# Expert halves of 88 + 88, transposes side by side, and the weighted sums on VectorE alone

## Chip, cores and metric

The kernel runs on one core of one Trainium2 chip. The metric is the device time of one execution in microseconds (us). A core has TensorE (PE: matrix multiplications and transposes, with PEld for its weight loads), VectorE (DVE), ScalarE (ACT), GpSimd (POOL) and SyncE (SP), which here only issues transfers.

## What is computed

The input is 4 x 1024 tokens of width 256. Six residual blocks follow each other, each on the layer-normalized input; the fourth and the sixth are the mixture of experts that this change touches, and the fifth is the "memory" layer between them:

```
x = x + 0.5 * L0_ffn(norm(x))        # dense + LoRA experts
x = x + L0_attn(norm(x))             # causal attention, 16 heads
x = x + 0.5 * L0_ffn(norm(x))
x = x + 0.5 * L1_ffn(norm(x))        # shared expert + 4 of 16 routed experts
x = x + L1_attn(norm(x))             # gated memory: a decayed scan along the tokens
x = x + 0.5 * L1_ffn(norm(x))

def L1_ffn(x):                       # D = 256, H = 176, 16 experts
    scores = sigmoid(x @ gate_w.T) + gate_b
    weights, indices = top_k(scores, 4); weights /= weights.sum(-1)
    shared = (silu(x @ w1_shared) * (x @ w3_shared)) @ w2_shared
    routed = sum over the 4 chosen e of  weights_e * (silu((x @ w1[e]) * (x @ w3[e])) @ w2[e])
    return shared + routed
```

## The kernel before

All tokens stay in SBUF as X: 32 tiles of 128 tokens. Each program stage is a block in which every engine has its own list of instructions, and semaphores order them. Loops are written with some turns unrolled and the rest in a hardware loop.

**One mixture of experts (`moe`)** has these stages. (1) `expert_tiles` with the shared expert over the 32 tiles of X, which also writes the normalized tiles to DRAM (`xhat`). (2) `route` on VectorE. (3) `invert_and_split`, which makes the lists of rows for each expert and cuts all expert weights into a high and a low part. (4) `expert_tiles` with the routed experts over 144 slot tiles: each holds 128 (token, choice) pairs of one expert; GpSimd gathers its rows from `xhat` and scatters its results to `y_rows` by indirect DMA.

**`expert_tiles`** is a software pipeline, and each engine runs its `step` once per tile. In step i TensorE does four things: the two transposes of the tile's rows (`ps_x`, L1025), six matmuls of tile i-1 into `ps_h` (L1035: for both halves of the input width the terms hi x hi, lo x hi, hi x lo), two transposes of the hidden values of tile i-2 (`ps_t`, L1049), and six matmuls of tile i-3 into `ps_y` (L1059). The hidden width of 176 is cut by `HK = (128, 48)`, so three of the six `ps_y` matmuls contract over 128 partitions and three over 48; `hid` is padded to 256 columns with zeros. ScalarE rounds the transposed values to the high part (L908, L924) and applies SiLU (L916, L934); VectorE makes the low parts (L964, L986), the product (L982) and takes the result out of PSUM (L995 for routed tiles, L1000 for the shared ones); for shared tiles it also makes the normalized rows (L146) and copies the router's logits (L980).

**GpSimd in the routed stage** issues in step i the gather of tile i (L1099), which waits until VectorE has read the buffer of tile i-4, and the scatter of tile i - `SCATTER_LAG` = i-6 (L1106). At the start seven gathers come before the first scatter; at the end six scatters follow the last gather.

**`Combine`** then adds to each tile of X its 4 rows of `y_rows`, weighted with `shares`. A group is 4 tiles. SyncE loads a group (4 transfers of 512 KB, L1351) once the whole group before it in that buffer has been used; there are two buffers. VectorE adds the first tiles of a group with 4 SCALAR_TENSOR_TENSOR each (L1388); GpSimd adds the last `pool_tiles` tiles with 4 TENSOR_TENSOR each (L1368 to L1372). After the first mixture this runs inside `smear`, the memory layer, with `pool_tiles=2`, and VectorE waits for GpSimd in `finish_group` before it takes the statistics (L76). After the second mixture it runs in `combine_and_store` with `pool_tiles=1`, and ScalarE stores each finished group of 512 KB (L1422).

In **`smear`** a turn of VectorE holds: the sums of group n, one half of the memory of group n-2 (L1550, L1558, L1565), the statistics of group n, in odd turns the normalization factors of a batch (L128 to L140), the normalization of group n-1 (L152), the other half of the memory, and for group n-3 the residual addition (L1593) with its statistics.

## Time and profile before

| | |
|---|---|
| runs shown | 2185.5, 2187.11 and 2187.86 us, median 2187.11 us |
| the profiled execution | 2185.36 us, its span 2183.6 us |
| TensorE busy | 1690.3 us (77%) |
| VectorE busy | 1533.9 us (70%) |
| GpSimd busy | 924.9 us (42%) |
| ScalarE busy | 804.1 us (37%) |
| mean granted TensorE clock | 0.888 of full |

The stages that the change touches, by the timeline: the shared experts from 639 to 724 us and from about 1473 to 1558 us, the routed experts from 866 to 1252 us and from 1701 to 2087 us, the memory layer with the first weighted sums from 1261 to 1465 us, and the last weighted sums with the store from 2095 us to the end. The shares of busy time above are averages over stages with different limits, so the rows below are taken per stage.

### The profile page before, as it was taken

To read this page: it belongs to the slowest core of one execution; us is meant where nothing else is said; L and a number is where in the kernel's file an instruction comes from. 1 tells how busy PE (TensorE), PEld (TensorE's weight loads), DVE (VectorE), ACT (ScalarE), POOL (GpSimd) and SP (SyncE) were. 2 spreads that over 40 slices of the span, in tenths; PEclk is the share of its full clock that TensorE was granted. 3 is DMA by queue.
4 is the path that set the end of the run, shared out by engine and by line. 5 is a ranking of instruction groups with operands and counts; after the bars stand their busy time and mean duration, and the time that the engine had idled before them with its cause. 6 is when DMAs were issued, how large, how long until landed. Compare 5 with 4: busy or idle time off the path is not lost. (4 is left out here: it accounts for less than half of the span.)

```text
span 2183.6 us, 42505 instructions
## 1 busy us (share of the span) xinstructions
PE 1690.3 (77%) x10500; PEld 1277.1 (58%) x10501; DVE 1533.9 (70%) x4258; ACT 804.1 (37%) x1873; POOL 924.9 (42%) x1018
## 2 busy tenths in 40 slices
PE   3978999997879337999999808779527899999910
PEld 3866333336868225888888704448415788888810
DVE  5754777776667898666666568867799566666658
ACT  1134555552124140555555402124240455555500
POOL 0001444432000081677777663300071577777734
PEclk9988999998889659999999958899758999999965
DMA  3046333320011140233333243101050233333356
GB/s 108 1 134 234 88 87 87 87 58 0 1 42 53 34 132 10 94 103 97 101 101 98 89 173 110 44 25 56 22 148 11 75 101 96 103 101 96 102 191 212
DMA packets 99568, 191.38 MB, mean 88 GB/s; under 512 B 21068, under 2 KB 55980, under 8 KB 99500
## 3 DMA queue, kind: packets, MB, share of 16 engines
q1 hardware_dynamic: 66408, 109.94, 16.0%
q0 software_dynamic: 27648, 75.53, 11.0%
q10 hardware_dynamic: 5456, 5.25, 0.7%
q8 instruction: 24, 0.39, 0.1%
q14 instruction: 32, 0.26, 0.0%
HBM read 123.53 MB, written 67.11 MB: 87 GB/s over the span
## 5 line engine op out<-in xcount | busy, mean ns | idle before, releaser
L1099 POOL DMA_INDIRECT moe_routed_rows<-xhat,moe_routed_column x288 | 280.2, 973 | 200.7 <-DVE moe_routed_column L940 113.8
L1106 POOL DMA_INDIRECT y_rows<-moe_y,moe_routed_y_column x288 | 285.5, 991 | 112.9 <-issue 96.5
L1283 POOL TENSOR_TENSOR moe_w_lo<-moe_invert_raw,moe_w_hi 128x352 f32 (+5 forms) x128 | 104.3, 851 | 431.0 <-ACT moe_w_hi L1273 431.0
L1323 PE MATMUL moe_invert_ps_inv<-moe_invert_of,moe_invert_at 128*128 128x144 f32 x512 | 113.9, 356 | 132.7 <-DVE moe_invert_of L1298 128.2
L1059 PE MATMUL moe_routed_ps_y<-moe_w_hi,moe_routed_hT_hi 128*128 x576 | 215.4, 374 | 0.3
L964 DVE TENSOR_TENSOR moe_routed_xT_lo<-moe_routed_ps_x,moe_routed_xT_hi 128x256 fp32r<-128x256 f32 x288 | 122.4, 425 | 130.0 <-ACT moe_routed_xT_hi L908 129.7
L1035 PE MATMUL moe_routed_ps_h<-moe_w_hi,moe_routed_xT_hi 128*128 x576 | 213.5, 371 | 0.1
L908 ACT CAST moe_routed_xT_hi<-moe_routed_ps_x 128x256 fp32r<-128x256 f32 x288 | 107.4, 373 | 276.4 <-PE moe_routed_ps_x L1025 275.5
L604 ACT ACTIVATE at_w<-at_s 128x1024 f32<-128x1024 f32 x192 | 155.7, 812 | 125.8 <-PE at_s L664 122.1
L982 DVE TENSOR_TENSOR moe_routed_hid_in<-moe_routed_first,moe_routed_ps_h 128x176 f32<-128x176 f32 x288 | 97.4, 338 | 129.4 <-ACT moe_routed_first L916 129.4
L1035 PE MATMUL moe_routed_ps_h<-moe_w_hi,moe_routed_xT_lo 128*128 x576 | 187.8, 326 | 0.0
L1035 PE MATMUL moe_routed_ps_h<-moe_w_lo,moe_routed_xT_hi 128*128 x576 | 187.6, 326 | 0.0
L1323 PEld LDWEIGHTS moe_invert_ps_inv<-moe_invert_of,moe_invert_at 128*128 128x128 f32 x512 | 83.9, 224 | 164.1 <-DVE moe_invert_of L1298 163.5
L683 PE MATMUL at_o<-at_w,at_v 128*32 128x512 f32 (+3 forms) x1536 | 166.3, 506 | 0.0
L1025 PE MATMUL moe_routed_ps_x<-ident,moe_routed_rows 128*128 128x128 f32 x576 | 127.3, 303 | 45.6 <-issue 31.4
L1059 PE MATMUL moe_routed_ps_y<-moe_w_hi,moe_routed_hT_lo 128*128 x576 | 160.7, 279 | 0.0
L1059 PE MATMUL moe_routed_ps_y<-moe_w_lo,moe_routed_hT_hi 128*128 x576 | 160.5, 279 | 0.0
L916 ACT ACTIVATE moe_routed_first<-moe_routed_ps_h 128x176 f32<-128x176 f32 x288 | 91.6, 318 | 171.5 <-PE moe_routed_ps_h L1035 171.5
L640 DVE SCALAR_TENSOR_TENSOR at_w<-at_s,at_mask 128x1024 f32<-128x1024 f32 (+3 forms) x128 | 104.5, 824 | 60.3 <-PE at_s L664 49.6
L995 DVE COPY moe_y<-moe_routed_ps_y 128x256 f32<-128x256 f32 x288 | 122.3, 425 | 16.4 <-PE moe_routed_ps_y L1059 1.6
L1298 DVE TENSOR_SCALAR moe_invert_of<-moe_y 128x144 f32<-128x144 f32 x256 | 131.7, 556 | 0.0
L1059 PEld LDWEIGHTS moe_routed_ps_y<-moe_w_hi,moe_routed_hT_hi 128*128 128x128 f32 x576 | 107.1, 186 | 39.1 <-issue 0.7
(263 smaller groups left out, 4202.0 us busy)
## 6 DMA issues: line engine op xcount, KB each, us to landing
parts<-pr_parts SPq DMA_DIRECT2D x16, 1024.0 KB, 6.0
sm_sm_combine_rows<-y_rows SPq DMA_DIRECT2D x32, 512.0 KB, 5.9
...
moe_routed_rows<-xhat,moe_routed_column POOLq DMA_INDIRECT x288
```

Of the source, the lines that this page charges most:

```text
L604: nc.scalar.activation(w[n % W_BUFS][:, :, c:], ps_s[n % S_SLOTS][:, :, c:], ACT.Relu).then_inc(w_ready[0], 1)
L683: last = nc.tensor.matmul(ps_o[qb][32 * j:32 * (j + 1), c:], v[p][:, kt, j * 2 * HD:(j + 1) * 2 * HD], w[n % W_BUFS][:, j % 2, c:], start= ...
L908: nc.scalar.copy(xT_hi[p % 2][:, :, :], ps_x[p % 2][:, 0:DIM].rearrange("p (k t) -> p k t", k=KD)).then_inc(xT_hi_ready, 1)
L964: nc.vector.tensor_tensor(xT_lo[q][:, :, :], ps_x[q][:, 0:DIM].rearrange("p (k t) -> p k t", k=KD), xT_hi[q][:, :, :].bitcast(F32), ALU.su ...
L995: nc.vector.tensor_copy(y[qn][:, :], ps_y[q][:, 0:DIM]).then_inc(y_ready, 1)
L1025: last = nc.tensor.transpose(ps_x[p % 2][:, k * P:(k + 1) * P], rows[p][:, k * P:(k + 1) * P], ident)
L1035: last = nc.tensor.matmul(ps_h[q][:, 0:cols], a[q][:, k, :], w13_of(b, k, expert), start=(m == 0), stop=(m == len(terms) - 1))
L1059: last = nc.tensor.matmul(ps_y[q][:, 0:DIM], a[q][0:HK[k], k, :], w2_of(b, k, expert), start=(m == 0), stop=(m == len(terms) - 1))
L1099: nc.gpsimd.indirect_dma_start(out=rows[p][:, :], out_offset=None, in_=source[:, :], in_offset=bass.IndirectOffsetOnAxis(ap=column[p][:, 0 ...
L1106: nc.gpsimd.indirect_dma_start(out=routed["out"][:, :], out_offset=bass.IndirectOffsetOnAxis(ap=y_column[q][:, 0:1], axis=0), in_=y[q][:, ...
L1298: last = nc.vector.tensor_scalar(of[q][:, k, :], iota_slot, high[:, 2 * q + k, bass.ds(t, 1)], pair_no[:, 2 * q + k, bass.ds(t, 1)], ALU.i ...
L1323: last = nc.tensor.matmul(ps_inv[:, :], at[q][:, k, :], of[q][:, k, :], start=(isinstance(n, int) and n == 0 and k == 0), stop=(k == 1), s ...
```

## The change

It does four things. (a) `HK` becomes (88, 88), the hidden values are no longer padded, and the zeroing goes. (b) In `expert_tiles` the transposes of the hidden values move next to those of the rows, one tile later (tile i-3), the `ps_y` matmuls go to tile i-4, and the work of ScalarE and VectorE on them moves with them; the pipeline is one step deeper. (c) `SCATTER_LAG` becomes 8. (d) `Combine` has no GpSimd part; VectorE adds all four tiles of a group in two halves of two tiles. SyncE reloads a half when it has been used, the statistics are taken per half, and the last stage stores halves of 256 KB.

```diff
-HK = (P, HID - P)
+HK = (HID // 2, HID // 2)
-SCATTER_LAG = 6
+SCATTER_LAG = 8
...
-        hid = [sb(f"hid{p}", [P, 2 * P]) for p in range(2)]
-        hT_hi, hT_lo = ([sb(f"hT_{n}{p}", [P, 2, P], F32R) for p in range(2)] for n in ("hi", "lo"))
+        hid = [sb(f"hid{p}", [P, HID]) for p in range(2)]
+        hT_hi, hT_lo = ([sb(f"hT_{n}{p}", [HK[0], 2, P], F32R) for p in range(2)] for n in ("hi", "lo"))
...
             # TensorE's step, after the transposes of the rows of tile i
+                    if live(i - 3, count):
+                        n, q = i - 3, (p - 3) % 2
+                        if routed:
+                            pe.wait_ge(hid_ready, n + 1)
+                        else:
+                            pe.wait_ge(prod_ready, n + 1)
+                        if some(n - 1):
+                            pe.wait_ge(hT_lo_ready, n - 1)
+                        for k in range(2):
+                            last = nc.tensor.transpose(ps_t[q][0:HK[k], k * P:(k + 1) * P],
+                                                       hid[q][:, k * HK[0]:k * HK[0] + HK[k]], ident)
+                        last.then_inc(h_turned, 1)
                     if live(i - 1, count):
...
-                    if live(i - 2, count):
...
-                            last = nc.tensor.transpose(ps_t[q][:, k * P:(k + 1) * P], hid[q][:, k * P:(k + 1) * P], ident)
-                        last.then_inc(h_turned, 1)
-                    if live(i - 3, count):
-                        n, q = i - 3, (p - 3) % 2
-                        expert = expert_of[p - 3] if routed else None
+                    if live(i - 4, count):
+                        n, q = i - 4, (p - 4) % 2
+                        expert = expert_of[p - 4] if routed else None
                         pe.wait_ge(hT_lo_ready, n + 1)
...
     def load(self, sp):
         def step(u, p):
-            if some(u):
-                sp.wait_ge(self.rows_added[p], u)
             for j in range(GT):
+                if some(u) and j % 2 == 0:
+                    sp.wait_ge(self.rows_used[p][j // 2], u)
                 sp.dma_start(self.rows[p][:, j], self.source[bass.ds(GT * (2 * u + p) + j, 1)].rearrange(
...
-    def add_last_tiles(self, pool):
...
-    def add_tiles(self, dve, chain, u, p, tiles):
+    def add_half(self, dve, chain, u, p, h):
 
+        tiles = (2 * h, 2 * h + 1)
         for j in tiles:
             dve.wait_ge(self.rows_loaded[p][j], 16 * (u + 1))
         for k in range(TOP_K):
...
-                chain.link(last, wait=(j == tiles[-1]))
-
-    def finish_group(self, dve, u, p):
-
-        dve.wait_ge(self.last_added, 2 * u + p + 1)
+                if k < TOP_K - 1:
+                    chain.link(last, wait=(j == tiles[-1]))
+        last.then_inc(self.rows_used[p][h], 1)
...
             def _(act):
                 def step(u, p):
-                    g = 2 * u + p
-                    act.wait_ge(combine.rows_added[p], u + 1)
-                    act.dma_start(out[bass.ds(GTOK * g, GTOK), :].rearrange("(j p) d -> p j d", p=P),
-                                  X[:, bass.ds(GT * g, GT), :]).then_inc(x_stored, 16)
+                    t = GT * (2 * u + p)
+                    for h in range(2):
+                        act.wait_ge(combine.rows_used[p][h], u + 1)
+                        act.dma_start(out[bass.ds(P * (t + 2 * h), 2 * P), :].rearrange("(j p) d -> p j d", p=P),
+                                      X[:, bass.ds(t + 2 * h, 2), :]).then_inc(x_stored, 16)
...
                     if live(n, GROUPS):
-                        adds.item(n)
-                        combine.add_tiles(dve, adds, u, p, combine.tiles)
+                        for h in range(2):
+                            adds.item(2 * n + h)
+                            combine.add_half(dve, adds, u, p, h)
+                            if h == 1:
+                                combine.finish_half(dve, u, p, 0)
```

What stands in a row on TensorE in the loop of the shared experts, before: the end of one step and the start of the next (`ps_x` transposed rows, `ps_h` first matmuls, `ps_t` transposed hidden values, `ps_y` second matmuls).

```order
L1035 MATMUL moe_shared_ps_h<-moe_ws_lo,moe_shared_xT_hi 128x368
L1049 MATMUL moe_shared_ps_t<-ident,moe_shared_hid 128x128 x2
L1059 MATMUL moe_shared_ps_y<-moe_ws_hi,moe_shared_hT_hi 128x256
L1059 MATMUL moe_shared_ps_y<-moe_ws_hi,moe_shared_hT_lo 128x256
L1059 MATMUL moe_shared_ps_y<-moe_ws_lo,moe_shared_hT_hi 128x256
L1059 MATMUL moe_shared_ps_y<-moe_ws_hi,moe_shared_hT_hi 128x256
L1059 MATMUL moe_shared_ps_y<-moe_ws_hi,moe_shared_hT_lo 128x256
L1059 MATMUL moe_shared_ps_y<-moe_ws_lo,moe_shared_hT_hi 128x256
L1025 MATMUL moe_shared_ps_x<-ident,moe_shared_rows 128x128 x2
L1035 MATMUL moe_shared_ps_h<-moe_ws_hi,moe_shared_xT_hi 128x368
```

And with the change:

```order
L1050 MATMUL moe_shared_ps_y<-moe_ws_hi,moe_shared_hT_lo 128x256
L1050 MATMUL moe_shared_ps_y<-moe_ws_lo,moe_shared_hT_hi 128x256
L1017 MATMUL moe_shared_ps_x<-ident,moe_shared_rows 128x128 x2
L1028 MATMUL moe_shared_ps_t<-ident,moe_shared_hid 88x128 x2
L1039 MATMUL moe_shared_ps_h<-moe_ws_hi,moe_shared_xT_hi 128x368
L1039 MATMUL moe_shared_ps_h<-moe_ws_hi,moe_shared_xT_lo 128x368
L1039 MATMUL moe_shared_ps_h<-moe_ws_lo,moe_shared_xT_hi 128x368
L1039 MATMUL moe_shared_ps_h<-moe_ws_hi,moe_shared_xT_hi 128x368
L1039 MATMUL moe_shared_ps_h<-moe_ws_hi,moe_shared_xT_lo 128x368
L1039 MATMUL moe_shared_ps_h<-moe_ws_lo,moe_shared_xT_hi 128x368
L1050 MATMUL moe_shared_ps_y<-moe_ws_hi,moe_shared_hT_hi 128x256
```

The four transposes now stand in a row, and the `ps_y` matmuls follow the `ps_h` matmuls directly; the number of instructions is the same.

VectorE in the memory layer, third turn, before (`X<-...combine_rows` are the weighted sums):

```order
L152 TENSOR_SCALAR sm_xn<-X,mean,rstd 128x256 x4
L1388 SCALAR_TENSOR_TENSOR X<-sm_sm_combine_rows,shares,X 128x256 x8
L1550 SCALAR_TENSOR_TENSOR sm_store<-sm_ps_v,sm_gate 128x512
L1558 SCALAR_TENSOR_TENSOR sm_kept<-sm_decay,sm_store 128x512
L1565 SCALAR_TENSOR_TENSOR sm_load<-sm_kept,sm_que 128x512
L76 BN_STATS stats<-X 128x6 x4
L152 TENSOR_SCALAR sm_xn<-X,mean,rstd 128x256 x4
```

And with the change:

```order
L152 TENSOR_SCALAR sm_xn<-X,mean,rstd 128x256 x4
L1358 SCALAR_TENSOR_TENSOR X<-sm_sm_combine_rows,shares,X 128x256 x16
L1371 BN_STATS stats<-X 128x6 x2
L1516 SCALAR_TENSOR_TENSOR sm_store<-sm_ps_v,sm_gate 128x512
L1524 SCALAR_TENSOR_TENSOR sm_kept<-sm_decay,sm_store 128x512
L1531 SCALAR_TENSOR_TENSOR sm_load<-sm_kept,sm_que 128x512
L1371 BN_STATS stats<-X 128x6 x2
L152 TENSOR_SCALAR sm_xn<-X,mean,rstd 128x256 x4
```

VectorE has 16 sums per turn instead of 8, and the statistics of the first half stand ahead of the memory.

## Rows read from the trace of the kernel before

**Rows 1.** busy us (instructions) of each engine in four stretches, granted clock, DMA share, GB/s
```profile
640.00:724.00 84.00, 83.07 (x510) 72.94 (x509) 58.77 (x190) 33.27 (x97) 0.00 (x0) 0.96 0.15 50
900.00:1000.00 100.00, 96.45 (x624) 84.35 (x622) 66.00 (x233) 52.50 (x156) 75.90 (x78) 1.00 0.32 101
1266.70:1430.40 163.70, 102.32 (x288) 54.62 (x288) 143.46 (x257) 25.55 (x33) 78.57 (x64) 0.79 0.27 99
2120.00:2125.00 5.00, 0.00 (x0) 0.00 (x0) 2.33 (x4) 0.00 (x0) 1.33 (x1) 0.50 1.03 407
```

**Rows 2.** timeline of TensorE, one step of the shared experts: start us, us, instruction
```profile
671.04 0.44 PE L1025 MATMUL moe_shared_ps_x<-ident,moe_shared_rows 128*128 128x128 f32 x2
671.23 0.41 PE L1035 MATMUL moe_shared_ps_h<-moe_ws_hi,moe_shared_xT_hi 128*128 128x368 f32 x1
671.48 0.33 PE L1035 MATMUL moe_shared_ps_h<-moe_ws_hi,moe_shared_xT_lo 128*128 128x368 f32 x1
...
672.33 0.38 PE L1049 MATMUL moe_shared_ps_t<-ident,moe_shared_hid 128*128 128x128 f32 x2
672.46 0.36 PE L1059 MATMUL moe_shared_ps_y<-moe_ws_hi,moe_shared_hT_hi 128*128 128x256 f32 x1
...
672.99 0.39 PE L1059 MATMUL moe_shared_ps_y<-moe_ws_hi,moe_shared_hT_hi 48*128 48x256 f32 x1
673.22 0.27 PE L1059 MATMUL moe_shared_ps_y<-moe_ws_hi,moe_shared_hT_lo 48*128 48x256 f32 x1
673.34 0.28 PE L1059 MATMUL moe_shared_ps_y<-moe_ws_lo,moe_shared_hT_hi 48*128 48x256 f32 x1
673.54 0.44 PE L1025 MATMUL moe_shared_ps_x<-ident,moe_shared_rows 128*128 128x128 f32 x2
```

**Rows 3.** timeline of TensorE, routed experts: first transposes of two loop turns
```profile
1108.31 0.43 PE L1025 MATMUL moe_routed_ps_x<-ident,moe_routed_rows 128*128 128x128 f32 x2 [0.40 <-issue]
...
1118.66 0.43 PE L1025 MATMUL moe_routed_ps_x<-ident,moe_routed_rows 128*128 128x128 f32 x2 [0.40 <-issue]
```

**Rows 4.** timeline of GpSimd, routed experts: two gathers in a row of the middle
```profile
1126.52 0.97 POOL L1099 DMA_INDIRECT moe_routed_rows<-xhat,moe_routed_column  x1 [0.30 <-issue]
...
1129.10 0.97 POOL L1099 DMA_INDIRECT moe_routed_rows<-xhat,moe_routed_column  x1 [0.30 <-issue]
```

**Rows 5.** timeline of GpSimd: the last gather of a routed stage, and its last scatter
```profile
1237.18 0.97 POOL L1099 DMA_INDIRECT moe_routed_rows<-xhat,moe_routed_column  x1 [0.30 <-issue]
...
1250.66 0.97 POOL L1106 DMA_INDIRECT y_rows<-moe_y,moe_routed_y_column  x1 [0.33 <-issue]
```

**Rows 6.** groups on VectorE, 1266.7 to 1430.4 us, shapes apart: busy us, mean ns
```profile
L1388 DVE SCALAR_TENSOR_TENSOR X<-sm_sm_combine_rows,shares,X 128x256 f32<-128x256 f32 x32 | 25.9, 850 | 5.5 <-DMA sm_sm_combine_rows<-y_rows 5.1
...
L152 DVE TENSOR_SCALAR sm_xn<-X,mean,rstd 128x256 f32 x16 | 5.5, 407 | 0.3 <-DVE rstd L140 0.3
...
L1593 DVE TENSOR_TENSOR X<-X,sm_ps_y 128x1024 f32 x4 | 4.9, 1218 | 2.2 <-PE sm_ps_y L1653 2.1
```

**Rows 7.** timeline of VectorE in the memory layer
```profile
1266.71 6.61 DVE L1388 SCALAR_TENSOR_TENSOR X<-sm_sm_combine_rows,shares,X 128x256 f32<-128x256 f32 x8 [5.11 <-DMA sm_sm_combine_rows<-y_rows]
...
1319.82 1.22 DVE L1558 TENSOR_TENSOR_SCAN sm_kept<-sm_decay,sm_store 128x512 f32<-128x512 f32 x1
...
1321.76 3.62 DVE L1388 SCALAR_TENSOR_TENSOR X<-sm_sm_combine_rows,shares,X 128x256 f32<-128x256 f32 x8
...
1366.04 8.53 DVE L1388 SCALAR_TENSOR_TENSOR X<-sm_sm_combine_rows,shares,X 128x256 f32 x6 [0.15 <-DVE X L1388]
...
1412.57 2.93 DVE L1388 SCALAR_TENSOR_TENSOR X<-sm_sm_combine_rows,shares,X 128x256 f32 x6 [0.15 <-DVE X L1388]
...
1431.03 0.69 DVE L1550 SCALAR_TENSOR_TENSOR sm_store<-sm_ps_v,sm_gate 128x512 f32<-128x512 f32 x1 [0.59 <-PE sm_ps_v L1643]
```

**Rows 8.** timeline of VectorE in the last stage
```profile
2102.42 12.07 DVE L1388 SCALAR_TENSOR_TENSOR X<-combine_rows,shares,X 128x256 f32<-128x256 f32 x12 [17.48 <-DMA combine_rows<-y_rows]
...
2179.96 0.06 DVE L1437 MEMSET combine_done<- 1x1 f32 x1
```

135 lines of the change are left out of this document (49 added, 86 removed).

## Prediction

> **What bounds the kernel now.** I read the windows first, stage by stage, because the averages mix stages with different limits. In the shared experts TensorE works 83.07 of 84 us and VectorE only 58.77 [rows 1]: TensorE is the bound, so what counts there is the spacing of its instructions, read from its timeline [rows 2]. In the routed experts two limits lie side by side. Two loop turns of TensorE, of four tiles each, begin 118.66 - 108.31 = 10.35 us apart [rows 3]. GpSimd's gathers follow each other in 2.58 us [rows 4], and a gather and a scatter of 0.97 with pauses of about 0.3 are just that; four make 10.3. In the memory layer VectorE works 143.46 of 163.7 us and TensorE 102.32 [rows 1], so VectorE is the bound, and the duration of its own sums says how it fares: eight take 3.62 us (0.45 each) while GpSimd does nothing, but six take 8.53 (1.42 each) beside GpSimd's additions, and 2.93 (0.49 each) in the loop without them [rows 7]. The last stage is the same work without a memory layer: its first twelve sums take 12.07 us, 1.01 each [rows 8]. All TensorE rows of stages one and two are at nearly full granted clock, 0.96 and 1.00 [rows 1].
>
> All sums below are made against the profiled execution of 2185.36 us; the median of the runs shown is 1.75 above it.
>
> **A. Halves of 88 and transposes side by side, shared experts.** A step is 673.54 - 671.04 = 2.50 us [rows 2]. Its plain spacings are 0.12 between two `ps_y` matmuls (673.22 to 673.34) and 0.17 between two `ps_h` matmuls ((672.33 - 671.48) / 5). What is above that: the first `ps_h` matmul after the transposes costs 0.25 (+0.08); the three spacings from 672.46 to 672.99 make 0.53 where plain ones make 0.36 (+0.17, after the transposes and before the first matmul over 48 rows); the next is 0.23 (+0.11); the last before the row transposes is 0.20 (+0.08); and the pair of row transposes takes 0.19 where the pair behind the matmuls takes 0.13 (+0.06). Matmuls over 48 rows are no longer there, and transposes stand in one place instead of two. Four transposes at 0.13 a pair (0.27), six `ps_h` matmuls (0.25 + 5 x 0.17 = 1.10) and six `ps_y` (0.72) make 2.09; I take 2.13, since something of the last change will stay. The saving is 0.37 a tile, 11.8 us over 32 tiles, less up to 0.9 for the extra pipeline step: 11 per stage, two stages, -22. The trace shows no matmul over 88 rows. If they still cost what the 48 rows do, only part of the transposes' cost goes: 2.30 to 2.35, or -10. On the good side VectorE limits: it works 58.77/84 of 2.50 = 1.75 a step [rows 1], and a step cannot fall below that plus its waits. The range of A is -8 to -26.
>
> On the 48 rows: the trace has them as +0.11 on entry and +0.08 on leaving. The Trainium skill ("TensorEngine Tiling (Array Packing)", Tiling Modes) says that changing the tiling mode drains TensorE, and names row tiles of 64 and 32 for a contraction of up to 64. By that rule 48 rows are in another mode than 128 and 88 are not, and the whole +0.19 goes; if instead every row count but 128 costs, that part stays.
>
> **B. Routed experts.** The same TensorE step, with a loop turn's pause of 0.40 [rows 3], would make four tiles in 4 x 2.05 to 2.13 + 0.45, about 8.7 to 9.0 us. GpSimd's work is not changed, so it becomes the bound at 10.30: from 10.35 a gain of 0.05 in each of 36 turns, 1.8 us. What TensorE saves becomes waiting for gathers, some 0.4 us a tile. `SCATTER_LAG` 8 moves two scatters of 0.97 + 0.32 behind the last gather, which therefore comes 2.6 earlier, less 1.0 by which the first of them starts later. After the last gather come 13.48 us [rows 5], which is mostly the pipeline's five or six last steps on TensorE; at 0.43 less each that is 2.1 less. Sum 5.5 per stage, -11. If GpSimd's tail of eight scatters takes longer than TensorE's, the last two terms vanish: -2. If the pause of 0.3 is not fixed, more than -11 (a rival below).
>
> **C. Memory layer.** GpSimd's 78.57 us [rows 1] go, and with them the slow forms. I build VectorE's turn from the rows without GpSimd. The last turn has eight sums, two of them before 1412.57, so it runs from 1411.6 to 1430.44 (where the wait of 0.59 for TensorE begins) [rows 7]: 18.8. Eight more sums at 0.49 to 0.52 make it 23. It is an odd turn; an even one lacks the normalization factors, eighteen small operations at some 0.2, and takes 19.1. Eight turns are 4 x 23.0 + 4 x 19.1 = 168.4. The first turns have less: no memory of a group before (two halves of 0.69 + 1.22 + 0.69 and a gap, together about 5.8 [rows 7]), no normalization (4 x 0.41 + gap, 1.9) and no residual addition with statistics (1.22 + 4 x 0.35, 2.6) [rows 6]. Turn 0 lacks all (10.3), turn 1 two of them (8.4), turn 2 the residual (2.6), turn 3 about 1: 22.3. So 146, where before the stretch from 1266.71 to the wait's end at 1431.03 took 164.3, of it 163.7 to the last turn's end: -17.5. Other bounds: -24, if no turn needs more than the fastest forms; -12, if TensorE's 102.32 us, now done at a mean clock of 0.79 [rows 1], are waited for once or twice more. Half groups of loads add no bytes (DMA share 0.27 [rows 1]).
>
> **D. Last stage.** The load is the floor: 16.8 MB in and 4.2 MB out at the 407 GB/s shown, where the DMA share is 1.03 [rows 1], are 52 us. VectorE's 16 sums of a group cost 16 x 0.45 = 7.25 in the two unrolled turns, and 16 x 0.49 + 0.5 = 8.3 in the six of the loop [rows 7]: 64.3, above the floor. The first two tiles land some 1.7 earlier than the three of before [rows 8]; from 2100.7 that gives 2165.0, and the last store, now of 256 KB, takes about 3.3 where 3.6 followed before. The end moves from 2183.6 to 2168.3: -15. Bounds: -8, if the loads come in bursts and each half waits 0.5; -22, if the loop's sums take 0.45.
>
> **Sum.** -22 - 11 - 17.5 - 15 = -65.5: 2185.4 becomes 2119.9 profiled, and 2121 as a median. The code around (one more step in prologue and epilogue) is within A.
>
> **Rivals.**
>
> *1. 88 rows cost as 48 do (0.10).* What speaks for it: the trace knows only 128 and 48, and the dearer spacing of 672.99 to 673.22 may be of any count below 128. Against: nothing in the rows. Only +0.14 of a shared step goes; A is -8 to -10, the rest stays, since GpSimd bounds B anyway: -65.5 + 13 gives 2121 + 13 = 2134, up to 2140 with B's tail.
>
> *2. Slower: VectorE's sums stay slow (0.04).* The mechanism: the 0.85 us mean of its sums in the memory layer [rows 6] comes from something other than GpSimd (the DMA writing into `combine_rows`, for which both were busy at the same times). Then VectorE takes over 64 sums at 0.85 in the memory layer (+54) and works 16 x 0.85 x 8 = 109 us in the last stage, to 2213 (+29); A and B give 33 back: +50, 2237. It is slower from a mean of about 0.68 a sum on. Against it: DMAs run in all these stretches, but 0.45 and 0.49 appear exactly where GpSimd has nothing to do [rows 7].
>
> The trace agrees here with two rules of the Trainium skill: "SBUF — State Buffer" (SBUF: two separate sides) calls the port pair that VectorE and GpSimd share an exclusive lock, and "Perfetto Trace Analysis" (Optimizing Scalar/DVE Operations) names GpSimd as a possible relief where VectorE is saturated, but adds that it might not help for this reason. By the relief alone, this change would be rival 2.
>
> *3. The clock (0.02).* TensorE will now wait in every routed step. In the memory layer, where it works 102.32 of 163.7 us, the granted clock is 0.79 in the mean; in the routed stage, busy 96.45 of 100, it is 1.00 [rows 1]. Were it to fall to its level of 1.2 GHz, a step would take up to twice 2.13 less the pauses, about 3.5, over GpSimd's 2.58: 2 x 144 x 0.92 = +265, near 2390. Against: it would still be busy about 85% of the time, with gaps of half a microsecond.
>
> *4. GpSimd is no bound (0.03).* If its 0.30 "issue" pauses were the echo of TensorE's pace, the routed stages would follow TensorE at 2.2 a tile: 288 x 0.4 = 115 less, about 2010. Against: the two gathers and their pauses make exactly 2.58.
>
> **How the numbers follow.** Forecast 0.78, rivals 0.10, 0.04, 0.02, 0.03, and 0.03 for a new wait that eats everything. The range is the forecast's bounds, drawn in since not all errors add (-81 to -40): 2105 to 2146; it holds rival 1. A measurement of this kernel tells about 0.2% (4 us) from no change. Faster 0.93: the forecast, rivals 1 and 4, and part of the rest; slower 0.05: rivals 2 and 3; 0.02 between.
>
> **What would show it.** In the profile after: a shared step of 2.13 with no spacing of 0.2 between `ps_y` matmuls (rival 1: one stays at 0.2); routed loop turns of 10.3 us with TensorE's idle time released by the gathers; VectorE's sums at 0.45 to 0.5 in every row and turns of 19 and 23 us; the last stage some 73 us from its first load. Wrong I would be above all if VectorE's sums were still at 0.7, or if GpSimd's pace changed without its work changing.

## The result and the profile after

The changed kernel takes 2101.16 us (median of 4 runs, 2100.2 to 2103.3) where the kernel before, run beside it, takes 2186.35: a ratio of 0.9616, 95% interval 0.9604 to 0.9628, or 85 us less by the medians. The forecast was 2121, range 2105 to 2146. The direction and most mechanisms were right, but the gain was 20 us larger than forecast and the time lies below the range. One execution of experiment 12 (below) took 7168 us where its others took 2142 to 2146, and it is left out of all comparisons. The profiled execution has a span of 2101.6 us, 82.0 less than before. Stage by stage, from the timelines of both (two numbers stand for the first and the second mixture):

| stretch | before | after | change | forecast |
|---|---|---|---|---|
| start of the shared experts (untouched work ahead) | 639.3 | 641.5 | +2.2 | 0 |
| shared experts, first and second | 84.3, 83.5 | 73.7, 73.6 | -10.6, -9.9 | -11, -11 |
| from their last product to the last product of the inversion | 139.8, 141.2 | 136.2, 136.2 | -3.6, -5.0 | 0 |
| routed experts, first gather to last scatter | 385.6, 385.5 | 375.0, 375.0 | -10.6, -10.5 | -5.5, -5.5 |
| memory layer, first sum to TensorE's last product | 195.7 | 181.3 | -14.4 | -17.5 |
| from the last scatter to the end | 96.9 | 77.4 | -19.6 | -15 |

(The gaps between these stretches changed by 0.1 us each at most.) The inversion is the stage that makes the lists of rows and splits the expert weights. The miss of 16.5 us in the sum is 10.1 in the routed stages, 8.6 in the inversions and 4.6 at the end, less 1.5 in the shared experts, 3.1 in the memory layer and 2.2 at the start. The start is untouched work, and it ends anywhere from 635.4 to 641.5 us in the traces of this case, so its 2.2 says nothing about the change.

TensorE in a shared step after, which answers to [rows 2] (start us, us, instruction):

```profile
679.69 0.28 PE L1050 MATMUL moe_shared_ps_y<-moe_ws_lo,moe_shared_hT_hi 88*128 88x256 f32 x1
679.81 0.38 PE L1017 MATMUL moe_shared_ps_x<-ident,moe_shared_rows 128*128 128x128 f32 x2
680.03 0.38 PE L1028 MATMUL moe_shared_ps_t<-ident,moe_shared_hid 128*88 128x128 f32 x2
680.16 0.42 PE L1039 MATMUL moe_shared_ps_h<-moe_ws_hi,moe_shared_xT_hi 128*128 128x368 f32 x1
...
681.26 0.28 PE L1050 MATMUL moe_shared_ps_y<-moe_ws_hi,moe_shared_hT_hi 88*128 88x256 f32 x1
681.38 0.28 PE L1050 MATMUL moe_shared_ps_y<-moe_ws_hi,moe_shared_hT_lo 88*128 88x256 f32 x1
...
681.62 0.28 PE L1050 MATMUL moe_shared_ps_y<-moe_ws_hi,moe_shared_hT_hi 88*128 88x256 f32 x1
...
681.96 0.38 PE L1017 MATMUL moe_shared_ps_x<-ident,moe_shared_rows 128*128 128x128 f32 x2
```

The step is 681.96 - 679.81 = 2.15 us instead of 2.50; all `ps_y` matmuls stand 0.11 to 0.12 apart, and no row has 48 rows. But the four transposes take 0.35 up to the first `ps_h` matmul, not the 0.27 of the forecast: the pair of `ps_t` starts 0.22 after the pair of `ps_x`.

The windows, which answer to [rows 1] (us, then busy us of PE, PEld, DVE, ACT, POOL, granted clock, DMA share, GB/s): shared experts, the first 100 us of the routed ones, the routed ones from 870 to 1210 us, and the memory layer from the first sum to the last turn's end.

```profile
641.00:715.00 74.00, 73.00 (x512) 71.84 (x512) 56.70 (x191) 32.23 (x97) 0.00 (x0) 0.94 0.17 57
855.00:955.00 100.00, 88.73 (x613) 84.12 (x614) 62.11 (x230) 50.43 (x158) 73.39 (x76) 0.95 0.31 99
870.00:1210.00 340.00, 300.20 (x2138) 284.60 (x2137) 217.73 (x803) 168.47 (x535) 259.19 (x266) 1.00 0.32 102
1244.00:1393.00 149.00, 102.80 (x287) 54.18 (x288) 129.44 (x321) 25.54 (x33) 0.00 (x0) 0.83 0.29 109
```

In the routed stage GpSimd is the bound in every turn: gathers come 10.27 to 10.29 us apart per four tiles, from the third turn to the last. TensorE now waits for them. Of its 39.8 idle us from 870 to 1210, 33.0 end with a gather (line waited for: us in total, times, longest):

```profile
PE moe_routed_ps_x L1017 <- DMA moe_routed_rows<-xhat,moe_routed_column: 33.0, 44, 1.2
```

VectorE in the memory layer, answering to [rows 7], and in the last stage, answering to [rows 8]:

```profile
1243.98 3.63 DVE L1358 SCALAR_TENSOR_TENSOR X<-sm_sm_combine_rows,shares,X 128x256 f32<-128x256 f32 x8 [5.08 <-DMA sm_sm_combine_rows<-y_rows]
...
1265.56 7.17 DVE L1358 SCALAR_TENSOR_TENSOR X<-sm_sm_combine_rows,shares,X 128x256 f32<-128x256 f32 x16
...
1326.77 3.72 DVE L1358 SCALAR_TENSOR_TENSOR X<-sm_sm_combine_rows,shares,X 128x256 f32 x8 [0.15 <-DVE X L1358]
1330.65 2.93 DVE L1358 SCALAR_TENSOR_TENSOR X<-sm_sm_combine_rows,shares,X 128x256 f32 x6 [0.15 <-DVE X L1358]
```

```profile
2036.92 3.63 DVE L1358 SCALAR_TENSOR_TENSOR X<-combine_rows,shares,X 128x256 f32<-128x256 f32 x8 [15.11 <-DMA combine_rows<-y_rows]
...
2056.72 3.72 DVE L1358 SCALAR_TENSOR_TENSOR X<-combine_rows,shares,X 128x256 f32 x8 [0.15 <-DVE X L1358]
...
2095.83 2.93 DVE L1358 SCALAR_TENSOR_TENSOR X<-combine_rows,shares,X 128x256 f32 x6 [0.15 <-DVE X L1358]
```

And the groups of its sums (busy us, mean ns), answering to [rows 6]:

```profile
L1358 DVE SCALAR_TENSOR_TENSOR X<-sm_sm_combine_rows,shares,X 128x256 f32<-128x256 f32 x64 | 27.9, 481 | 6.1 <-DMA sm_sm_combine_rows<-y_rows 5.2
L1358 DVE SCALAR_TENSOR_TENSOR X<-sm_sm_combine_rows,shares,X 128x256 f32 x64 | 27.8, 480 | 3.6 <-DVE X L1358 1.2
```

No sum is slow any more: 0.45 and 0.46 us each in the unrolled part and in the loop by the timeline, 0.48 in the group's mean, where it was 0.85. VectorE is busy 129.4 of 149.0 us, where it was 143.5 of 163.7, and has twice the sums.

### The profile page after: what moved, and what is told of

Same layout as the page of the kernel before. It is cut to its first block and busy times, and to the rows that moved or that the text cites. A ratio compares the mean times of both kernels' runs of the same rounds, so it can differ in the third digit from the quotient of the medians.

```text
span 2101.6 us, 42807 instructions
## 1 busy us (share of the span) xinstructions
PE 1609.3 (77%) x10500; PEld 1266.7 (60%) x10501; DVE 1473.3 (70%) x4342; ACT 776.2 (37%) x1873; POOL 807.5 (38%) x922
## 3 DMA queue, kind: packets, MB, share of 16 engines
q1 hardware_dynamic: 66068, 109.94, 16.2%
## 5 line engine op out<-in xcount | busy, mean ns | idle before, releaser
L1274 POOL TENSOR_TENSOR moe_w_lo<-moe_invert_raw,moe_w_hi 128x352 f32 (+3 forms) x128 | 106.3, 865 | 544.9 <-ACT moe_w_hi L1264 544.9
L1314 PE MATMUL moe_invert_ps_inv<-moe_invert_of,moe_invert_at 128*128 128x144 f32 x512 | 121.6, 375 | 116.4 <-DVE moe_invert_of L1289 111.9
L1017 PE MATMUL moe_routed_ps_x<-ident,moe_routed_rows 128*128 128x128 f32 x576 | 120.4, 291 | 94.0 <-DMA moe_routed_rows<-xhat,moe_routed_column 80.9
L1314 PEld LDWEIGHTS moe_invert_ps_inv<-moe_invert_of,moe_invert_at 128*128 128x128 f32 x512 | 90.2, 239 | 149.2 <-DVE moe_invert_of L1289 148.8
L1050 PE MATMUL moe_routed_ps_y<-moe_w_hi,moe_routed_hT_hi 88*128 x576 | 162.9, 283 | 0.3
L1050 PE MATMUL moe_routed_ps_y<-moe_w_hi,moe_routed_hT_lo 88*128 x576 | 162.3, 282 | 0.0
L1050 PE MATMUL moe_routed_ps_y<-moe_w_lo,moe_routed_hT_hi 88*128 x576 | 161.8, 281 | 0.0
L979 DVE TENSOR_TENSOR moe_routed_hid_in<-moe_routed_first,moe_routed_ps_h 128x176 f32<-128x176 f32 x288 | 97.1, 337 | 89.2 <-ACT moe_routed_first L922 82.8
L929 ACT ACTIVATE moe_routed_hid<-moe_routed_hid_in 128x176 f32<-128x176 f32 x288 | 100.8, 350 | 121.7 <-DVE moe_routed_hid_in L979 121.7
L1017 PEld LDWEIGHTS moe_routed_ps_x<-ident,moe_routed_rows 128*128 128x128 f32 x576 | 64.1, 142 | 123.6 <-issue 78.7
```

Of the source, the lines that this page charges most:

```text
L1017: last = nc.tensor.transpose(ps_x[p % 2][:, k * P:(k + 1) * P], rows[p][:, k * P:(k + 1) * P], ident)
L1050: last = nc.tensor.matmul(ps_y[q][:, 0:DIM], a[q][0:HK[k], k, :], w2_of(b, k, expert), start=(m == 0), stop=(m == len(terms) - 1))
L1274: nc.gpsimd.tensor_tensor(piece(1, j, e), raw[p][j][:, :], piece(0, j, e).bitcast(F32), ALU.subtract).then_inc(low_ready[p][j], 1)
L1314: last = nc.tensor.matmul(ps_inv[:, :], at[q][:, k, :], of[q][:, k, :], start=(isinstance(n, int) and n == 0 and k == 0), stop=(k == 1), s ...
```

## The experiments

Each was run beside the kernel before on the same chip, and the second number is that kernel's median there. "Changed kernel" is the one of the result (2101.2). "..." marks what is cut from an edit.

**1. Lag 8 alone**

```diff
-SCATTER_LAG = 6
+SCATTER_LAG = 8
```

> The kernel before with SCATTER_LAG 8 alone. In before, each routed stage has two places where a scatter starts 2.4 to 2.65 us late with nothing visible to wait for, at the same loop turns in both stages; scatters there run just 0.81 us behind the column they need. Theory (a scatter that waits for VectorE's column loses a whole tile once it just misses it): with lag 8 no scatter waits in the middle, the pauses go (5.0 per stage), the last gather comes another 2.6 earlier and the tail gives part of it back: 5 to 8 us less per stage, 10 to 16 in all, about 2173. Rival (the pauses are GpSimd's own, as of code loading): they stay, and the time falls by 0 to 5, about 2183.

Measured: 2179.8 us against 2186.1, ratio 0.9973 (0.9959 to 0.9987), 6 us less: between the two. In the first routed stage the last gather ends 367.2 us after the start of the first instead of 372.1, but the tail from there to the end of the last scatter is 16.2 us instead of 13.5. The late scatters that it speaks of, called pauses below, can be seen in the trace of the kernel before (GpSimd; in brackets the idle time before the row and what ended it):

```profile
1014.45 0.99 POOL L1106 DMA_INDIRECT y_rows<-moe_y,moe_routed_y_column  x1 [0.30 <-issue]
1015.74 0.97 POOL L1099 DMA_INDIRECT moe_routed_rows<-xhat,moe_routed_column  x1 [0.30 <-issue]
1019.66 1.00 POOL L1106 DMA_INDIRECT y_rows<-moe_y,moe_routed_y_column  x1 [2.95 <-issue]
1020.97 0.97 POOL L1099 DMA_INDIRECT moe_routed_rows<-xhat,moe_routed_column  x1 [0.30 <-issue]
```

Such a scatter, with 2.95 us of idle time where 0.30 is usual, stands in each stage as the 114th DMA, and one with 2.69 as the 220th, at the same places in both stages. With lag 8 they are still the 114th and the 220th, shortened to 2.19 and 2.00. As the scatter is another tile's there, the place hangs on the count of GpSimd's DMAs in the stage, not on a tile. The theory said that no pause stays with lag 8, its rival that they do not change. Neither came out.

**2. Halves of 88 + 88 alone** (`HK`, the unpadded `hid`, transposes of 88 columns; transposes where they were, lag 6)

```diff
-HK = (P, HID - P)
+HK = (HID // 2, HID // 2)
...
-                            last = nc.tensor.transpose(ps_t[q][:, k * P:(k + 1) * P], hid[q][:, k * P:(k + 1) * P], ident)
+                            last = nc.tensor.transpose(ps_t[q][0:HK[k], k * P:(k + 1) * P],
+                                                       hid[q][:, k * HK[0]:k * HK[0] + HK[k]], ident)
```

> The kernel before with halves of 88 + 88 alone (transposes where they were, lag 6). If going from 128 rows to 48 and back costs the 0.19 that stands above the plain spacings: shared step 2.50 to 2.31, two stages 12 us less; the routed step on TensorE falls under GpSimd's 2.57, and by the theory of the missed column the two late scatters per stage (5.0) go too, with the 0.05 a turn: some 6 per stage. About 2163. If 88 rows cost as 48 do: step 2.50 to 2.55, about 2186. If the late scatters are GpSimd's own: about 2173.

Measured: 2146.4 us against 2186.1, ratio 0.9814 (0.9792 to 0.9835): 40 us less, 17 more than expected. One shared step:

```profile
679.86 0.38 PE L1020 MATMUL moe_shared_ps_x<-ident,moe_shared_rows 128*128 128x128 f32 x2
680.00 0.41 PE L1030 MATMUL moe_shared_ps_h<-moe_ws_hi,moe_shared_xT_hi 128*128 128x368 f32 x1
...
681.09 0.38 PE L1042 MATMUL moe_shared_ps_t<-ident,moe_shared_hid 128*88 128x128 f32 x2
681.23 0.36 PE L1053 MATMUL moe_shared_ps_y<-moe_ws_hi,moe_shared_hT_hi 88*128 88x256 f32 x1
681.42 0.28 PE L1053 MATMUL moe_shared_ps_y<-moe_ws_hi,moe_shared_hT_lo 88*128 88x256 f32 x1
...
682.01 0.39 PE L1020 MATMUL moe_shared_ps_x<-ident,moe_shared_rows 128*128 128x128 f32 x2
```

It takes 682.01 - 679.86 = 2.15 us, the same as in the changed kernel. So the halves alone give the whole gain of the step. Beside the 0.09, 0.11 and 0.08 around the 48 rows, the row transposes' own pair falls from 0.19 to 0.14. The first `ps_y` matmul after the transposes still costs 0.19. The pauses of the routed stage shrink to 1.75 and 1.33. In the profiled execution, which at 2152.0 was the slowest of four (the others from 2143.0), the shared stages are 20.6 us shorter, the routed ones 10.3 and the inversions 6.7. The expectation had no term for the last.

**3. Halves of 128 + 48 in the changed kernel** (transposes side by side, lag 8, new sums)

```diff
-HK = (HID // 2, HID // 2)
+HK = (P, HID - P)
...
```

> The changed kernel with the halves back at 128 + 48 (padding and zeroing too), transposes still side by side. Shared step from about 2.1 to 2.3 (row change 0.09 + 0.11 and leaving it), 64 tiles: 10 to 13 us slower than the changed kernel, about 2112; the routed stage stays bound by GpSimd at 10.28 a turn (TensorE's 4 x 2.3 + 0.45 = 9.7) and shows no late scatter. If the row size costs nothing: 2101. If TensorE matters in the routed stage after all: above 2125.

Measured: 2135.3 us against 2186.1, ratio 0.977 (0.9753 to 0.9786), 34 above the changed kernel where 12 was expected. A shared step:

```profile
681.22 0.44 PE L1022 MATMUL moe_shared_ps_x<-ident,moe_shared_rows 128*128 128x128 f32 x2
681.49 0.38 PE L1035 MATMUL moe_shared_ps_t<-ident,moe_shared_hid 128*128 128x128 f32 x2
...
682.97 0.28 PE L1056 MATMUL moe_shared_ps_y<-moe_ws_lo,moe_shared_hT_hi 128*128 128x256 f32 x1
683.17 0.38 PE L1056 MATMUL moe_shared_ps_y<-moe_ws_hi,moe_shared_hT_hi 48*128 48x256 f32 x1
683.40 0.28 PE L1056 MATMUL moe_shared_ps_y<-moe_ws_hi,moe_shared_hT_lo 48*128 48x256 f32 x1
...
683.72 0.44 PE L1022 MATMUL moe_shared_ps_x<-ident,moe_shared_rows 128*128 128x128 f32 x2
```

It takes 2.50 us, as before the change: 0.20 and 0.23 around the first matmul over 48 rows, and now 0.27 between the two pairs of transposes. The inversions are back at 141.3 and 140.1 us. There is no pause in the routed stages. Against the changed kernel the shared stages are 21.0 us longer, the inversions 9.0 and the routed stages 3.1: the expectation took the step for 2.3, and it had no term for the inversions.

**4. The sums alone** (`Combine` and what uses it; experts as before)

```diff
-    def add_last_tiles(self, pool):
...
-    def add_tiles(self, dve, chain, u, p, tiles):
+    def add_half(self, dve, chain, u, p, h):
```

> The kernel before with the weighted sums all on VectorE alone. From the trace of the changed kernel: memory layer 14.5 less, last stage with its start 19 less: 33 less, about 2153, with the sums at 0.45 to 0.5 us. If part of that came from the routed stage ending otherwise, less than 30. The stretch between the shared experts and the first gather, which became 3.6 and 4.9 us shorter in the changed kernel with no edit in it, should stay as before here if it hangs on the experts' halves, and shrink if it hangs on the buffers of the sums.

Measured: 2151.6 us against 2186.1, ratio 0.9844 (0.9828 to 0.9861), 34 less, as expected. The inversions stay at 139.8 us each: their shortening belongs to the halves. The edit does more than take GpSimd's share away: loads are released by half groups, and the stores are halved. Experiment 12 holds GpSimd's part alone.

**5. The changed kernel with lag 6**

```diff
-SCATTER_LAG = 8
+SCATTER_LAG = 6
```

> The changed kernel with SCATTER_LAG 6 again. GpSimd's pauses before the 114th and the 220th DMA of a routed stage were seen with halves of 88 alone (1.46 and 1.0 us) and with lag 8 alone (1.9 and 1.7), not where transposes are moved and the lag is 8. If the deeper pipeline removed them, they stay away here and only the start and the tail differ: the last gather 2.6 later, some of it given back in the tail, 0 to 4 us slower in all, about 2104. If it takes lag 8 together with the deeper pipeline, they come back with 1 to 3 us each: about 2110. With four steps between gather and result, lag 6 may also make every scatter wait: then TensorE and GpSimd wait for each other in every tile, and a turn is above 10.4 us: 2110 to 2125.

Measured: 2194.5 us against 2185.2, ratio 1.0034 (1.0019 to 1.0049): 93 above the changed kernel, far more than any of the theories gave. Most routed turns take 11.2 to 12.1 us, and those with the 114th DMA 13.5, as the pauses are back too (2.38 and 1.88 us in the first stage). What GpSimd waits for in the first routed stage:

```profile
POOL y_rows L1097 <- DVE moe_routed_y_column L988: 45.7, 35, 2.6
```

The deeper pipeline puts the result one step later, so with lag 6 the scatter stands in GpSimd's queue before its result is ready, and the gathers behind it wait too. Both routed stages are 47.9 and 47.5 us longer than in the changed kernel, which is all of the 93. Lag and depth belong together.

**6. 88 + 88 and lag 8, transposes where they were** (experiment 2, and)

```diff
-SCATTER_LAG = 6
+SCATTER_LAG = 8
```

> The kernel before with halves of 88 + 88 and SCATTER_LAG 8, the transposes where they were. If halves and lag are what counts and the moving of the transposes nothing (a shared step is 2.16 us with 88 alone, 2.15 in the changed kernel, 2.51 with the transposes moved and 128 + 48), this is the changed kernel but for the sums: 2101 + 34 = 2135, with no pauses of GpSimd in the routed stages. If the moved transposes (or the deeper pipeline) are what takes the pauses away: two pauses of 1 us or more per stage remain, 2139 or more.

Measured: 2135.3 us against 2185.2, ratio 0.9774 (0.9757 to 0.9792). There is no pause.

**7. The changed kernel with the sums of before.** It differs from 6 in the moved transposes and the deeper pipeline alone:

```diff
-    def add_half(self, dve, chain, u, p, h):
+    def add_tiles(self, dve, chain, u, p, tiles):
...
```

> The changed kernel with the weighted sums of before (GpSimd adds two tiles of four in the memory layer and one of four at the end). Halves, moved transposes and lag 8 stay. Against the kernel before with 88 + 88 and lag 8 (2135.3) it has the moved transposes and the deeper pipeline only. If these are worth nothing: 2134 to 2137. If the earlier transposes count in the routed stage: below 2132.

Measured: 2135.3 us against 2185.8, ratio 0.9768 (0.9751 to 0.9784), the same median as in 6 to 0.1 us. Side by side or not, the transposes of the hidden values are worth nothing that these runs could tell (each ratio is good to 4 us). So the 85 us of the change are 51 of the halves with lag 8 (experiment 6) and 34 of the sums (experiment 4, and the changed kernel against this one).

**8. 88 + 88, lag 7** (experiment 2 with `SCATTER_LAG = 7`) and **9. the changed kernel, lag 7**

```diff
-SCATTER_LAG = 8
+SCATTER_LAG = 7
```

> The kernel before with halves of 88 + 88 and SCATTER_LAG 7. With lag 6 a scatter starts 1.9 to 3.1 us after its result and GpSimd pauses twice per stage (1.5 and 1.0 us); with lag 8 it is 7.1 to 7.3 and there is no pause. Theory: with lag 7 the distance is 4.5 to 5, above the 3.4 up to which pauses were seen: none, and the time is that of lag 8, 2135 to 2137. Rival (the pauses depend on the lag itself): 0.5 to 1.5 us each remain, 2138 to 2142.

Measured: 2136.4 us against 2186.9, ratio 0.9784 (0.9761 to 0.9807), and no pause. 

> The changed kernel with SCATTER_LAG 7. With 6 a routed turn takes 11.3 us and the kernel 2194.5, with 8 it takes 10.28 and 2101. In the changed kernel a scatter starts 4.9 to 5.9 us after its tile's result is there; one tile less is 2.6 less, 2.3 to 3.3, still no wait. Theory (GpSimd pauses before its 114th and 220th DMA only where the scatters follow their results within 3.4 us): the pauses come back, 1 to 3 us each, a turn stays at 10.28: 2104 to 2112. If lag 6 is slow for another reason than a scatter that waits (the ring of gather, TensorE and scatter is a tile too short), 7 is slow too: above 2120.

Measured: 2105.1 us against 2186.9, ratio 0.9637 (0.9612 to 0.9661), turns of 10.30, and the 114th DMA, here a gather, has 0.83 us of idle time before it in the first stage and 1.11 in the second (the 220th has 0.30 as usual). The theory of the expectations was that the distance decides: the time from the end of VectorE's copy of the scatter's column to the start of the scatter. At the scatters among the 100th to the 113th DMA it is 0.8 to 3.4 us in the kernel before and in 1, 2, 4, 5 and 9, and all of these have the pause; it is 4.5 to 7.3 in the changed kernel and all the others, and none has it, whatever the lag. But the distance is not the whole of it: around the 220th DMA of experiment 9 it is 2.3 to 3.3 us, and there is no pause. Why GpSimd pauses after just so many DMAs is not shown.

**10. Halves of 112 + 64 in the changed kernel**

```diff
-HK = (HID // 2, HID // 2)
+HK = (112, 64)
...
```

> The changed kernel with halves of 112 + 64 (the second padded to 112 for the transposes). It tells which row counts cost. The Trainium skill (TensorEngine Tiling (Array Packing), Tiling Modes) names row tiles of 64 for contractions of up to 64: by that rule the three ps_y matmuls over 64 rows change the mode, and the shared step is 2.5 as with 128 + 48, time about 2130. If only the 48 rows were at fault: step 2.15, time 2101.

Measured: 2132.3 us against 2185.2, ratio 0.9756 (0.974 to 0.9773). The rows where the second half begins:

```profile
681.28 0.28 PE L1056 MATMUL moe_shared_ps_y<-moe_ws_lo,moe_shared_hT_hi 112*128 112x256 f32 x1
681.49 0.39 PE L1056 MATMUL moe_shared_ps_y<-moe_ws_hi,moe_shared_hT_hi 64*128 64x256 f32 x1
681.72 0.28 PE L1056 MATMUL moe_shared_ps_y<-moe_ws_hi,moe_shared_hT_lo 64*128 64x256 f32 x1
681.83 0.27 PE L1056 MATMUL moe_shared_ps_y<-moe_ws_lo,moe_shared_hT_hi 64*128 64x256 f32 x1
682.04 0.44 PE L1022 MATMUL moe_shared_ps_x<-ident,moe_shared_rows 128*128 128x128 f32 x2
```

0.21, 0.23, and 0.21 before the transposes: 64 rows cost what 48 do, while matmuls over 112 and 88 rows stand 0.12 apart as those over 128 do. A shared step takes 2.50 us again. The Trainium skill ("TensorEngine Tiling (Array Packing)", Tiling Modes) lists row tiles of 64 and 32 as modes of their own and says that changing the mode drains TensorE. The trace agrees in that 64 and 48 rows cost and 88 and 112 do not, and the price here is 0.35 us per step. The inversions are 141.4 and 140.1 us here, as with 128 + 48.

**11. The inversion without GpSimd.** GpSimd's 64 subtractions in each inversion (the low parts of the experts' weights) are left out, and the low parts are zero: GpSimd writes the zeros at the start of the stage.

```diff
...
-                        nc.gpsimd.tensor_tensor(piece(1, j, e), raw[p][j][:, :], piece(0, j, e).bitcast(F32), ALU.subtract
-                                                ).then_inc(low_ready[p][j], 1)
...
+                for w in (w13[1], w2[1]):
+                    nc.gpsimd.memset(w[:, :, :, :].rearrange("p k e n -> p (k e n)").bitcast(F32), 0.0)
```

> The changed kernel without GpSimd's 64 subtractions in the stage that inverts the lists and splits the weights: the low parts of the experts' weights are not computed but set to zero once by GpSimd at the stage's start. It measures what GpSimd's additions beside VectorE cost in that stage, where VectorE is the bound: 108.8 us of its 138.9 lie on two lines. If these are lengthened by GpSimd, as the sums in the memory layer are, the operation that sets of (0.546 us in the mean now, 0.579 before) falls to 0.3 to 0.4 and each stage becomes 15 to 40 us shorter: 2030 to 2070. If they are as slow by themselves, less than 5 us: about 2100.

Measured: 2052.3 us against 2185.2, ratio 0.9393 (0.9374 to 0.9412): 49 below the changed kernel. VectorE's two lines in the first inversion (busy us, mean ns), of the kernel before, of the changed one, and here:

```profile
L1298 DVE TENSOR_SCALAR moe_invert_of<-moe_y 128x144 f32<-128x144 f32 x128 | 68.9, 579 | 0.0
L1295 DVE TENSOR_TENSOR moe_invert_at<-moe_y 128x256 f32<-128x256 f32 x64 | 40.1, 627 | 4.3 <-PE moe_invert_ps_inv L1323 1.5 <-PEq L1146 0.3
```

```profile
L1289 DVE TENSOR_SCALAR moe_invert_of<-moe_y 128x144 f32<-128x144 f32 x128 | 64.7, 546 | 0.0
L1286 DVE TENSOR_TENSOR moe_invert_at<-moe_y 128x256 f32<-128x256 f32 x64 | 40.5, 633 | 4.6 <-PE moe_invert_ps_inv L1314 2.0 <-PEq L1137 0.3
```

```profile
L1283 DVE TENSOR_SCALAR moe_invert_of<-moe_y 128x144 f32<-128x144 f32 x128 | 54.1, 466 | 0.0
L1280 DVE TENSOR_TENSOR moe_invert_at<-moe_y 128x256 f32<-128x256 f32 x64 | 27.0, 422 | 4.6 <-PE moe_invert_ps_inv L1308 1.5 <-PEq L1137 0.3
```

They take 109.0 us, 105.2 and 81.1. VectorE is the bound there, and each stage becomes 24 us shorter (136.2 to 112.4 the first). That is not all that GpSimd costs, for it still writes the zeros. This is what happens meanwhile:

```profile
748.28 16.52 POOL L1271 MEMSET moe_w_lo<- 128x11264 f32 x2 [220.89 <-POOLq L1137]
748.66 9.28 DVE L1283 TENSOR_SCALAR moe_invert_of<-moe_y 128x144 f32<-128x144 f32 x2
757.86 0.41 DVE L1280 TENSOR_TENSOR moe_invert_at<-moe_y 128x256 f32<-128x256 f32 x1
758.19 6.79 DVE L1283 TENSOR_SCALAR moe_invert_of<-moe_y 128x144 f32<-128x144 f32 x2
...
765.22 0.61 DVE L1283 TENSOR_SCALAR moe_invert_of<-moe_y 128x144 f32<-128x144 f32 x2
```

Two MEMSETs of GpSimd take 9.5 and 7.1 us, and beside each of them one TENSOR_SCALAR of VectorE, which takes 0.35 us otherwise, stands until the MEMSET ends (9.2 and 6.7 us). The TENSOR_TENSOR that starts beside the second MEMSET takes its usual 0.41. So the zeros cost about 15 us, and the subtractions more than 24. Experiment 13 has a stage with neither.

That the change took 3.6 and 5.0 us off these stages shows in the same two lines (109.0 to 105.2) and goes with the halves in every run: with 88 + 88 the stage takes 135.5 to 137.6 us, with 128 + 48 and with 112 + 64 it takes 139.3 to 141.4. What differs in it is the pieces of the weights, which SyncE loads, ScalarE rounds and GpSimd subtracts. That VectorE loses less to GpSimd with two equal pieces is likely, but no run isolates it.

**12. The company without the division.** GpSimd does additions of the same sizes as before again in the memory layer, on rows that nobody reads; VectorE keeps all sums and does not wait for GpSimd's results.

```diff
+                    for j in (2, 3):
+                        pool.wait_ge(combine.rows_loaded[p][j], 16 * (u + 1))
+                        chain.link(both(spare[:, :, :], spare[:, :, :], spare[:, :, :], ALU.add))
...
```

> The changed kernel, with GpSimd doing the additions of before again in the memory layer (64 TENSOR_TENSOR of the same sizes, after the third and the fourth tile of a group are loaded), but on rows of its own that nobody reads: VectorE keeps all its sums and waits for nothing. It holds the division of the work apart from the company of GpSimd. If GpSimd at work is what lengthens VectorE's sums (0.45 us alone, 1.4 beside it), the memory layer, now 181 us, becomes longer by a good part of GpSimd's 79 us: 25 to 50 us, 2126 to 2151, and the sums are 0.6 to 0.9 in the mean. If before it was the division (the wait in finish_group and the chained single sums): within 5 us of 2101.

Measured: 2144.4 us against 2185.4, ratio 0.9806 (0.9789 to 0.9822), 43 above the changed kernel. The profile comes from a further run of the same kernel:

> The same kernel as in a_dummy (spare additions of GpSimd in the memory layer), for a usable profile: its time was 43 us above the changed kernel's, but the execution that was profiled ran TensorE several times slower than all others. If the company of GpSimd lengthens VectorE's operations, the profile shows the sums at 0.6 to 0.9 us in the mean (0.48 in the changed kernel), scans and loads longer too, all 43 us between the first sum and the end of the memory layer (181 to 224 us), and the last stage as it was. If something else was delayed, the sums stand at 0.48 and the time lies in waits.

Measured: 2142.5 us. The groups of the sums:

```profile
L1358 DVE SCALAR_TENSOR_TENSOR X<-sm_sm_combine_rows,shares,X 128x256 f32<-128x256 f32 x64 | 48.6, 804 | 6.3 <-DMA sm_sm_combine_rows<-y_rows 5.4
L1358 DVE SCALAR_TENSOR_TENSOR X<-combine_rows,shares,X 128x256 f32 x96 | 41.5, 481 | 5.5 <-DVE X L1358 1.8
```

The sums of the unrolled turns, mostly beside GpSimd, take 0.80 us in the mean, those of the last stage, without it, 0.48 as ever. The memory layer becomes 221.5 us long where it was 181.3, and VectorE is busy 194.4 us in it instead of 146.5: its operations became longer, it did not wait. Not all did: BN_STATS of 128x256, also where it runs beside GpSimd, takes 0.40 to 0.42 us as without it. Adding 78 us of GpSimd's work for nothing costs 40 us, so GpSimd's company alone explains more than the whole gain of that stage.

**13. A version that uses it.** The two mixtures have the same experts' weights. The first one stores the low parts in DRAM, the second loads them, and GpSimd has nothing to do in the second inversion.

```diff
+                            if first:
+                                sp.dma_start(low_dram[j][:, bass.ds((e - 2) * cols, cols)], piece(1, j, e - 2).bitcast(F32)
+                                             ).then_inc(low_moved, 16)
...
+                        if not first:
+                            sp.dma_start(piece(1, j, e).bitcast(F32), low_dram[j][:, bass.ds(e * cols, cols)]
+                                         ).then_inc(low_moved, 16)
```

> The changed kernel, in which the first mixture also stores the low parts of the experts' weights (10.5 MB) in DRAM and the second one loads them from there, so that GpSimd has no subtractions in the second inversion. Without the subtractions in both stages 49 us went (2101.2 to 2052.3), 32 of each stage's 101 us of sets less some 7 of start. If it is GpSimd beside VectorE that costs, half of it goes: 23 to 25 us less, about 2077. If the added transfers (10.5 MB in each stage of some 105 us) slow VectorE or come too late: 2085 or more. First stage unchanged within 1 us.

Measured: 2066.3 us against 2186.9, ratio 0.9452 (0.9424 to 0.948): 35 below the changed kernel, 10 more than expected. VectorE's line in the second inversion, where GpSimd does nothing:

```profile
L1306 DVE TENSOR_SCALAR moe_invert_of<-moe_y 128x144 f32<-128x144 f32 x128 | 39.3, 350 | 0.0
```

It takes 0.350 us each time instead of 0.546, and TensorE's products there take 62.1 us instead of 101.2. Up to the last product the stage takes 97.1 us instead of 136.2: 39 less, where leaving the subtractions out but writing zeros (experiment 11) gave 24. But the first gather comes 11.2 us after the last of these products, where 2.7 is usual. The first inversion, expected unchanged, became 3.0 us shorter; why is not shown.

**14. Those loads on ScalarE's queue**

```diff
-                            sp.dma_start(piece(1, j, e).bitcast(F32), low_dram[j][:, bass.ds(e * cols, cols)]
+                            act.dma_start(piece(1, j, e).bitcast(F32), low_dram[j][:, bass.ds(e * cols, cols)]
```

> The kernel that keeps the low parts in DRAM (a_keep, 2066.3), with the loads of the low parts issued by ScalarE instead of SyncE. In a_keep the first gather of the second mixture comes 11.2 us after TensorE's last product of the inversion, where it comes 2.7 after it elsewhere: the low parts land late, behind the raw weights in SyncE's one queue. If the queue's order is the cause: up to 8 us less, 2058 to 2062. If the bytes are (15.8 MB in 62 us): 2066.

Measured: 2063.5 us against 2185.8, ratio 0.9442 (0.9426 to 0.9458), and the first gather comes after 8.1 us instead of 11.2. The interval overlaps that of 13, so the order of the queue is at most a small part of the time. That the bytes are the rest is not shown; the DMA share of 0.90 from 1535 to 1600 us speaks for it (the loads of such a stage are 17.3 MB in the trace of experiment 13, not the 15.8 of the expectation). Both versions beat both kernels.

## Why the prediction came out as it did

**A, shared experts: right in size, wrong in one attribution.** Forecast -22, measured -20.5, step 2.15 for 2.13. The +0.19 around the 48 rows was right, as was that 88 rows pay nothing (rival 1 fell by experiment 2). But 0.14 of the step was put down to transposes standing in two places. Experiments 2 and 3 show that moving them saves nothing: 128 + 48 with moved transposes is 2.50, 88 + 88 without moving them 2.15. Of the 0.14, the 0.06 at the pair of row transposes goes with the row count; the 0.08 at the first `ps_y` matmul is gone in the changed kernel, but comes back between the two pairs (0.22 where a pair stood 0.14 ahead of what follows).

**B, routed experts: this is the step that failed.** "Sum 5.5 per stage" was 10.6. Its terms: the turns were put at 1.8 and gave 6.6 (33 groups of four gathers, from the third on, take 345.7 us before and 339.1 after in the first stage, by the timelines): 5.0 of it are two pauses of GpSimd in each stage, which the trace of before showed and the sum, taken over one steady turn, left out. The start was put at 1.6 and gave 3.9: two scatters fewer ahead of the last gather are 2.6, and the waits among GpSimd's first ten DMAs, which the forecast let grow by 1.0, fell by 1.2 (2.07 and 0.63 us before, 1.17 after). The tail was put at 2.1 and gave 0.2 and nothing: eight scatters at 1.29 are 10.3 us where six were 7.7, and two of them still wait for VectorE (1.23 and 1.20). The forecast had named this case, that GpSimd's tail takes longer, and not taken it. `SCATTER_LAG`, a term of 1 or 2 us in the forecast, decides over 93 us once the pipeline is deeper. That GpSimd is the bound at 10.28 a turn was right, and only the 1.6 that is left of the 6.6 is what the forecast meant by its 1.8.

**The inversions, which the forecast left at zero**, gave 8.6. The step that failed is "the code around": no edit there moves an instruction, but the weights' pieces have other sizes (experiments 3, 4 and 10), and GpSimd works on them beside a VectorE that is the bound (experiment 11). How the sizes act is open. The forecast had the price of GpSimd's company in its hands (1.42 us against 0.45) and did not ask where else the two meet.

**C, memory layer: right, 3 too much.** The sums run at 0.45 to 0.46 as forecast. Even turns take 21.5 us, not 19.1 (1304.2 to 1325.8), because in each VectorE waits 2.1 us for TensorE's `sm_ps_y` and 1.1 for ScalarE; odd ones take 22.9 (forecast 23.0).

**D, last stage: right, 4.5 too little.** A half takes 3.87 us in the loop and 4.05 once in four, 7.84 a group where 8.3 was taken; that is nearly 3 us over six groups. The first sum comes 12.7 us after the last scatter instead of 15.7, where 1.7 of gain had been taken.

**Rival 2** (VectorE's sums stay slow) is refuted by the group means, and its explanation by experiment 12. **Rival 3** did not come: TensorE waits in the routed stage, and its granted clock from 870 to 1210 us is 1.00, the upper level of 2.4 GHz, with 300.2 of 340 us busy. The 0.95 of the window above comes from its start, 855 to 865 us, at 0.50 to 0.58. **Rival 4** did not come: GpSimd's pause of 0.30 stands between its DMAs in the steady turns after as before. The range failed at its lower end, because the bound of B on the good side was drawn from steady turns, and because no term stood for stages without an edit.
